# Edge stage: rows of node numbers from a DRAM table in place of TensorE transposes

### What is the reference?

```python
h = jnp.maximum(_layernorm(x, axis=-1), 0.0)              # x: 50000 x 256
mean, var = jnp.mean(h, axis=0), jnp.var(h, axis=0)
h = (h - mean) * jax.lax.rsqrt(var + EPS) * gamma + beta
feat_in, feat_out = h @ W_in + b_in, h @ W_out + b_out
a_in = segment_sum(feat_in[src] * iw[:, None], dst)       # 25000 edges, sorted by dst
a_out = segment_sum(feat_out[dst] * ow[:, None], src)
xi = concatenate((a_in, a_out), axis=1) @ W_x2i + b_x2i
i_i, i_n = split(xi, 2, axis=1)
h_i, h_n = split(h @ W_h2h, 2, axis=1)
gate, new = sigmoid(i_i + h_i), tanh(i_n + h_n)
return x + new + gate * (h - new)
```

### What does the change do?

A DRAM table holds the node numbers of every tile as rows, both directions side by side. SyncE stores it at the start from the edge lists, before its first load of x, and in the edge stage loads one row of it to all 128 partitions for each tile, into four buffers in SBUF. The comparisons read those buffers. In SyncE's order the row loads stand behind the x loads of stage 1 and ahead of those of stage 3. The transposes, their PSUM buffer and their semaphore are gone.

```diff
+    ids = nc.dram_tensor("edge_ids", [TILES, 2, P], F32).ap()
...
+        node_rows = sb("node_rows", [P, SLOTS, 2, P])
...
-        idx_ps = bank[0][:, 0:2 * P].rearrange("p (d r) -> p d r", d=2)
...
-        cols_ready, idxT_ready = sems("cols_ready idxT_ready")
+        cols_ready, ids_stored = sems("cols_ready ids_stored")
+        nodes_in = [sem(f"nodes_in_{b}") for b in range(SLOTS)]
...
+            sp.wait_ge(rows_ready, 1)
+            for k in range(2):
+                for blk in range(2):
+                    w = (P, TILES - P)[blk]
+                    sp.dma_start(ids[blk * P:blk * P + w, k, :], edge_rows[0:w, k, blk, :]).then_inc(ids_stored, 16)
+
             def load1(group, turn, b):
...
             over_groups(sp, load1)
+
+            sp.wait_ge(ids_stored, 4 * 16)
+
+            def load_nodes(t, turn, b):
+                before(sp, cross_ready, t, SLOTS)
+                sp.dma_start(node_rows[:, b].rearrange("p d r -> p (d r)"),
+                             ids[bass.ds(t, 1)].rearrange("t d r -> t (d r)").to_broadcast([P, 2 * P])).then_inc(nodes_in[b], 16)
+            over_tiles(sp, load_nodes)
 
             sp.wait_ge(h_ready, GROUPS)
             sp.wait_ge(spare_used, 1)
...
-            def merges(t, b):
-
-                nodes, last = idx_ps, (b - 1) % SLOTS
+            def merges(t, turn, b):
+
+                nodes, last = node_rows[:, b], (b - 1) % SLOTS
                 dve.wait_ge(cols_ready, t + 1)
-                dve.wait_ge(idxT_ready, t + 1)
+                dve.wait_ge(nodes_in[b], turn * 16 + 16)
...
-            def spread_indices(t, b):
-
-                pe.wait_ge(cols_ready, t + 1)
-                before(pe, cross_ready, t, 1)
-                for d in range(2):
-                    ins = transpose(idx_ps[:, d, :], cols[:, b, d:d + 1].to_broadcast([P, P]), ident[:])
-                ins.then_inc(idxT_ready, 1)
-
-
             pe.wait_ge(bn_cols_ready, 1)
-            spread_indices(0, 0)
...
-                if is_tile(t + 4):
-                    spread_indices(t + 4, b)
```

More of the change, by code:

```diff
@@ L908, in tile @@
                 if is_tile(t + 3):
-                    merges(t + 3, (b + 3) % SLOTS)
+                    merges(t + 3, turn + (b + 3) // SLOTS, (b + 3) % SLOTS)
                 if is_tile(t + 5):
```

### Where does the old version spend its time?

How to read it: one execution, slowest core, us unless ns; L and a number is a source line. 1 busy time by engine, 2 the same in 40 slices (tenths; PEclk the granted TensorE clock), 3 DMA queues, 4 the chain that set the end, 5 groups by cost and what they waited for, 6 DMA issues and landing times.

```text
span 2423.4 us, 41404 instructions
## 1 busy us (share of the span) xinstructions
PE 2120.8 (88%) x9840; PEld 1602.3 (66%) x9840; DVE 2158.5 (89%) x7506; ACT 1549.8 (64%) x3059; POOL 1758.7 (73%) x1201
## 2 busy tenths in 40 slices
PE   2555554799999999999999999998899998999997
PEld 1444443477777777777777777776677776777775
DVE  3888887899999999999999999996799999999998
ACT  1666665566666666666666666666577766777764
POOL 2111112388888888888888888886899999999997
PEclk9555555799999999999999999999899999999999
DMA  8999998488888887788888888887688988888985
GB/s 307 399 393 397 403 394 330 122 125 124 124 124 125 125 124 125 124 124 124 124 124 125 125 124 124 124 124 109 222 303 294 299 288 274 283 298 296 302 291 182
DMA packets 147901, 517.78 MB, mean 214 GB/s; under 512 B 20828, under 2 KB 21608, under 8 KB 122856
## 3 DMA queue, kind: packets, MB, share of 16 engines
q0 software_dynamic: 90576, 260.37, 52.1%
q1 hardware_dynamic: 57240, 256.43, 30.9%
HBM read 259.73 MB, written 256.98 MB: 213 GB/s over the span
## 4 chain that ended last, share of the span: by engine, by line
DMA 35%; POOL 24%; DVE 22%; issue 11%; ACT 4%; PE 2%; SPq 1%; DVEq 0%; POOLq 0%; ACTq 0%
DMA pre_gates<-pres,rows_u 25%; DMA xs<-in_x 8%; POOL pres L476 6%; POOL hs L511 4%; POOL g L521 3%; DVE psum L950 3%; POOL hs L516 3%; ACT hs L544 2%; POOL M L511 2%; POOL pre_gates L490 2%; DVE ln_stats L756 2%; DVE e_stats L841 2%; POOL merge L521 2%; DVE out_lo L828 2%; POOL more_results L521 1%
## 5 line engine op out<-in xcount | busy, mean ns | idle before, releaser
L490 POOL DMA_INDIRECT pre_gates<-pres,rows_u x392 | 616.4, 1572 | 143.1 <-issue 119.8
L476 POOL DMA_INDIRECT pres<-in_x,gather_cols x392 | 384.1, 980 | 154.3 <-DMA pre_gates<-pres,rows_u 97.8
L1030 PE MATMUL psum<-ident,hs 128*128 128x128 f32 (+1 forms) x782 | 191.2, 426 | 180.6 <-ACT hs L544 180.5
L1059 PE MATMUL psum<-Wh_hi,gT_hi 128*128 128x512 f32 (+1 forms) x782 | 326.2, 417 | 7.4 <-DVE g L972 2.5
L1059 PE MATMUL psum<-M_hi,gT_hi 128*128 128x512 f32 x784 | 327.3, 417 | 0.0
L1061 PE MATMUL psum<-M_hi,gT_lo 128*128 128x512 f32 x784 | 311.4, 397 | 0.0
L1061 PE MATMUL psum<-Wh_hi,gT_lo 128*128 128x512 f32 (+1 forms) x782 | 310.7, 397 | 0.0
L1060 PE MATMUL psum<-Wh_lo,gT_hi 128*128 128x512 f32 (+1 forms) x782 | 310.6, 397 | 0.0
L1060 PE MATMUL psum<-M_lo,gT_hi 128*128 128x512 f32 x784 | 310.1, 396 | 0.0
L1030 PEld LDWEIGHTS psum<-ident,hs 128*128 128x128 f32 (+1 forms) x782 | 153.0, 223 | 219.3 <-issue 160.6
L466 POOL DMA_DIRECT2D pre_gates<-pres x94 | 50.1, 533 | 328.6 <-DMA pre_gates<-pres 328.4
(11 more groups left out here) (165 smaller groups left out, 5505.0 us busy)
## 6 DMA issues: line engine op xcount, KB each, us to landing
pre_gates<-pres POOLq DMA_DIRECT2D x98, 1024.0 KB, 7.4
pres<-pre_gates SPq DMA_DIRECT2D x97, 1024.0 KB, 7.7
xs<-in_x SPq DMA_DIRECT2D x146, 512.0 KB, 7.2
out<-g SPq DMA_DIRECT2D x49, 512.0 KB, 8.0
Wx<-in_x SPq DMA_DIRECT2D x24, 512.0 KB, 9.1
out<-merge SPq DMA_DIRECT2D x24, 512.0 KB, 9.0
out<-more_results SPq DMA_DIRECT2D x24, 512.0 KB, 8.1
pres<-in_x,gather_cols POOLq DMA_INDIRECT x392, 3.7
```

What stands on the lines that cost most here:

```text
L476: nc.gpsimd.indirect_dma_start(out=xg[d][t % SLOTS], out_offset=None, in_=x, in_offset=bass.IndirectOffsetOnAxis(ap=gather_cols[:, t, d:d ...
L490: nc.gpsimd.indirect_dma_start(out=pre, out_offset=bass.IndirectOffsetOnAxis(ap=rows_u[:, t % SLOTS, d:d + 1], axis=0), in_=pre_new[d][t % ...
L1030: ins = transpose(hT_ps1[b][c][:, j * n_p:(j + 1) * n_p], hs[0:n_p, b, j, c * P:(c + 1) * P], ident[0:n_p, 0:n_p])
L1059: mm(to, left_hi, right_hi, start=first, stop=False)
```

### How long did it take before?

| what | value |
|---|---|
| time, median of 3 runs (lowest to highest) | 2426.91 us (2426.61 to 2430.15) |
| time of the profiled execution, and its span | 2425.02 us, 2423.4 us |
| 1000 to 1580 us (edge stage): PE, DVE, ACT, POOL busy | 576.72, 531.28, 381.34, 467.93 us of 580 |
| the same: DMA share, rate | 0.81, 124 GB/s |
| 1680 to 1700 us (end of the edge stage): PE, DVE, POOL busy | 6.12, 3.40, 11.08 us of 20 |
| 420 to 440 us (before the edge stage): DMA share | 0.00 |
| first use of x by ScalarE; the last of the edge lists lands | 50.38 us; about 31.3 us |

### What happened to the run time?

Run time went up by 1.9%.

The changed kernel took 2473.92 us (median of 4 runs, 2469.61 to 2477.09) against 2427.34 us for the kernel before on the same chip: a ratio of 1.0189, with a 95% interval of 1.0167 to 1.0210, that is 46.6 us slower. The profiled execution has a span of 2468.0 us (2423.4 before).

The account below looks back on a forecast made before the run. The prediction took GpSimd to bound the edge stage at 6.33 us a tile. All terms were zero except 6 us for x loads at the stage's end: 2427 + 6 = 2433 us, between 2420 and 2470.

Parts of the forecast that it names:

- GpSimd sets the pace with 6.33 us a tile: Edge stage: two scatters and two gathers a tile with constant gaps take 6.33 us; 196 tiles make 1241 us.
- relief of TensorE and VectorE is worth nothing: Edge stage: dropping two 272 ns transposes and reading SBUF in six comparisons a tile counts as zero.
- 60 to 120 ns shorter each: Edge stage: possible gain of VectorE's six comparisons from SBUF operands, about half a microsecond a tile, counted as zero.
- The landing of a scatter has about 1.5 us to spare: Edge stage: landing 4.84 us, next same-direction scatter after 6.33 us; the row load uses half the slack, cost zero.
- the term put at zero: Edge stage: cost of the added load of 128 rows of 1 KB a tile lengthening the scatters' landing, counted zero.
- the bad way: Edge stage: much worse case, a landing pushed past 6.33 us, adding 196 times the excess.
- The eight x loads of the last stage: Edge stage's end: 4 MB now issued behind the last row load, among the last scatters, counted as 6 us lost.
- Later x loads at the start cost nothing: Kernel start: x loads wait for edge lists, some 20 us later, but ScalarE first uses x later still: zero.

### Why was the prediction wrong?

The main cause of the 46.6 us: the 128 KB load of node numbers that the change adds to every tile shares the 16 DMA engines with the scatter that is in flight when SyncE issues it. That is nearly always the scatter of the in direction, the first of the two of a tile. It landed 5.59 us after its issue on average in place of 4.87; the next in scatter has to wait for it and starts 0.82 to 0.83 us after the landing. Landing and restart together pass the 6.33 us of GpSimd's own work in 65% of the tiles, and the pace went from 6.336 to 6.580 us a tile: 41.6 us over the 170 tiles that were measured. In the trace the in scatter's 128 row packets took 3.08 us from first to last in place of 2.36, the out scatter's 2.39 in place of 2.37. The cause is shown by adding the loads alone to the kernel before, with nothing reading them: the same ratio as the whole change, 1.0189; by cutting those loads to one partition: 1.0009; and by splitting each load in two, half a tile apart, in the changed kernel: 1.0058. Whether it is the loads' bytes or their number of packets stays open, as these went down together.

Point by point:

- GpSimd sets the pace with 6.33 us a tile, and relief of TensorE and VectorE is worth nothing: right for the kernel before. With the change TensorE's busy time fell from 577 to 541 us of 580 and no time came of it; with the loads split, where the scatters hardly waited for landings, the pace was 6.367 us and so no better than the 6.336 of before. The comparisons did not get 60 to 120 ns shorter each, as was allowed for: four of the six stayed at about 345 ns, two went from 407 and 405 to 359 and 347 ns.
- The landing of a scatter has about 1.5 us to spare and the load uses half of it, so it costs nothing: this is the step that failed. The spare time was taken as pace minus landing. Between the landing and the next scatter's start lie another 0.82 to 0.83 us when it waits for that landing, so that 6.33 - 4.87 - 0.83 = 0.63 us was free. That price could be read in the chain of waits of the kernel before, at the stage's end, where a scatter that landed after 4.84 us was followed by the next of its direction after 5.62 us, 0.78 us later. The load's effect on the landing was estimated well at half of 1.5 us (0.72 us measured), but the term put at zero came to 0.244 us a tile. At the mean landing the excess would be 5.59 + 0.83 - 6.33 = 0.09 us; the rest comes of the spread, as a tenth of the in landings took 6.04 us or more and the short ones give nothing back, since GpSimd's own work then sets the tile. The prediction named a landing pushed beyond 6.33 us as the bad way; with the restart the limit was 5.50 us.
- The eight x loads of the last stage, which SyncE now issues among the last scatters, cost 6 us: right in kind and, by the trace, in size (6.4 us lost from tile 180 to the last scatter, where landings of 9.00 and 7.83 us appear). Putting them back to the start of the edge stage won 14 us, give or take 7, in the timing and 8 us in the trace.
- Later x loads at the start cost nothing: right. ScalarE's first use of x came at 51.27 us in place of 50.38, and tile 10 began 0.4 us earlier than before.

The Trainium skill, "DMA: Bandwidth & Descriptors", section "Queues, rings and completion order", says of arbitration that "each SDMA engine round-robins between the queue rows it has work for, at *packet* granularity". The trace agrees as far as it goes: the loads, on a queue of their own, took 0.66 us of every engine per tile, their packets ran among those of the in scatter, and that scatter landed 0.72 us later. The Trainium skill, "GPSIMD Engine Reference", section "1. Specifications", says that GpSimd's SBUF interfaces are shared with VectorE and that instructions of VectorE with two SBUF inputs contend for them, as four of the comparisons now are. In this trace GpSimd's scatters went from 1573 to 1586 ns and its gathers from 980 to 982 ns, 0.03 us a tile; with the loads added but the comparisons left in PSUM the scatters took 1572 ns. That would be 6 of the 46 us if all of it told on the pace, but no cost shows there: on one chip the pace was 6.546 us a tile with the loads added and the comparisons left in PSUM, and 6.543 with them reading SBUF (the changed kernel with its x loads put back ahead, scatters of 1589 ns).

### What carries over to other kernels?

A transfer that has to land before the next one may start is a loop of its own: its period is the landing plus the time from landing to the next start, and both are read from a stretch where nothing else holds the loop up, such as the stage's end here (0.78 us from landing to start there, 0.82 in the middle of the stage). Compare that sum, not the landing, with the period of the bounding engine before adding traffic. A mean DMA share well below one says little about it: it stayed at 0.81 while the loop became the limit; on another chip it was 0.77 with the loads added whole, where the loop was the limit, and 0.83 with the loads split, where it was not. Where traffic must be added beside such a loop, issue it in pieces timed so that each falls on another transfer (some 32 of 46 us came back so), and keep bulk loads away from a stretch that is bound by landings.

### What did the runs show that was not expected?

- From the last completion update of a scatter to the start of the next one that waits for it, 0.82 us at least while gathers stand between them and 0.78 us where they do not, in every kernel of this study.
- The load hurts the transfer that it meets and hardly any other. In the changed kernel, the 71 loads issued 0.5 to 1.0 us after the start of an in scatter (700 to 1500 us) went with landings of 5.5 to 6.1 us of that scatter; the 8 issued 1.5 to 2.0 us after it went with 4.6 to 5.0 us, and the out scatter that followed landed after 4.97 us on average. So a load issued a microsecond later might cost next to nothing; no run tries that alone.
- Moving an fp32 operand of 128 elements a partition from PSUM to SBUF did not shorten a two-tensor comparison at all (345 and 346 ns).
